# A graph network of four layers on one core: one gathered tile in fifty-six is fetched row by row from SyncE in the first and last layer

## The chip, the cores and the metric

The kernel runs on one core of a Trainium2 chip. The metric is the device time of one execution in microseconds. Engines are named as the profile names them: PE is TensorE, DVE is VectorE, ACT is ScalarE, POOL is GpSimd, SP is SyncE (it only issues transfers and waits; its rows carry SPq, the queue of instructions that issue DMAs). A change of 0.2% is about what a measurement of this kernel can tell from none.

## What is computed

There are 6250 nodes with 128 features, and 100000 edges sorted by their destination. Each of four layers reads the row of every edge's source node, makes a message of it and sums the messages by destination. Cut to what matters here:

```python
x = layernorm(x + segment_sum(edge_weight[:, None] * x[src], dst))          # layer 0
x = layernorm(x + gat(x, src, dst, ...))                                    # layer 1: attention
x = layernorm(x + mlp_messages(x, src, dst, edge_attr_64, ...))             # layer 2
# layer 3
nsum = segment_sum(x[src], dst)
h_neigh = where(deg > 0, nsum / max(deg, 1), 0)
x = layernorm(x + 3 * (att_low * relu(fs + fn) + att_high * relu(fs - fn) + att_mlp * identity))
```

Layers 0 and 3 do nothing to a row but weigh it (layer 0) and sum it. The change is in these two.

## The kernel before

**Tiles.** 128 edges are a tile and four tiles a quad (`TQ = 4`, 512 edges). There are 196 quads in a layer (`NQ`). A quad's rows lie in one of 14 places of a ring in SBUF (`RING = 14`, `quad_rows`, line 217): places 0 to 6 in `g`, places 7 to 13 in `nodes` (layers 0 to 2) or `work` (layer 3). Quad i has place i mod 14. A turn of the ring is 14 quads.

**POOL** gathers: for each tile one indirect DMA reads 128 rows of 512 bytes, at the row numbers that `srct` holds (line 582). It does this quad after quad, and before every fourth quad i it waits until the first i - 10 quads of the layer are done (line 579), so it is 10 to 14 quads ahead at most.

**PE** sums a quad (`sum_ranks`, line 737): four products of a tile's rows with its one-hot matrix, into one of four PSUM banks. The last product raises `partial_done`. In layer 3 PE waits for the next quad's gathers ahead of a quad's last product (line 757); in layer 0 a product of a histogram (`count`, line 765) carries this wait.

**DVE** waits for `partial_done`, adds the bank to its window of `acc` (line 1504) and builds the one-hots of a later quad (line 1517 in layer 3). **ACT** then clears the bank (line 1100) and raises `banks_cleared`, for which PE waits four quads later.

**SP** has a program of its own, in order. In layer 0 it waits for 42 quads, stores the scan's penalties and clears three tables (lines 440 to 453), and then waits for `hist_dve` (line 455), the end of the histogram. In layer 3 it has loaded what the layer's end needs (lines 525 to 527) and waits in `load_degrees(1)` and `load_blocks` for that end. In layers 1 and 2 it issues four window loads for each quad (line 499). A transfer whose address is computed while the kernel runs takes its row number from a register that `loaded_values` (line 373, its instruction is on line 375) loads from SBUF, up to 16 at a time. `load_blocks` (line 479) is of this kind: 128 rows to 128 rows with an instruction for the address ahead of each transfer.

Of the kernel before, what the change touches and what calls it, by code (L numbers as in the profile page):

```python
# [44 lines left out]
P = 128  # L45
HC = D // HEADS
TQ = 4
# [34 lines left out]
PE_QUADS, DVE_QUADS, SP_QUADS = 4, 7, 4  # L82
FULL_TILES = -(-EDGES // P)
# [5 lines left out]
def gnn_program(nc, x, src_e, dst_t, prev_t, next_t, dst_e, last_row, weight_e, rel_t,  # L89
# [4 lines left out]
    with ExitStack() as ctx:  # L94
# [22 lines left out]
        iota_i = sb("iota_i", [P, P], I32)  # L117
        iota_ci = sb("iota_ci", [P, 1], I32)
# [174 lines left out]
        gathered = [sem(f"gathered{s}") for s in range(RING)]  # L293
        partial_done, partial_copied, banks_cleared = (sem(n) for n in ("partial_done", "partial_copied", "banks_cleared"))
# [65 lines left out]

        def quad_gathered(l, i):

            tiles = TQ * ((NQ // RING) * l + i // RING + 1)
            if i % RING == RING - 1:
                tiles -= (TQ - LAST_TILES) * (l + (i == NQ - 1))
            return 16 * tiles
# [41 lines left out]
        def _(sp):  # L408
# [45 lines left out]

            sp.wait_ge(hist_dve, 3)
# [73 lines left out]
            load_node_ranks(2 * NBAT + 1)  # L529
            load_degrees(1)  # L530
# [11 lines left out]
        def _(pool):  # L542
# [28 lines left out]
            def gather_quads(l, table):  # L571

                rows_used, before = ((partial_done, FILLS), (weighted, 2), (expanded[2], WRING), (partial_done, FILLS + 3 * NQ))[l]
                if l == 0:
                    pool.wait_ge(src_in, 16)
                    pool.sem_inc(pool_step, 1)
                for i in range(NQ):
                    if i % GATHER_QUADS == 0 and i + GATHER_QUADS > RING:
                        pool.wait_ge(rows_used, before + i + GATHER_QUADS - RING)
                        pool.sem_inc(pool_step, 1)  # L580
                    for t in range(tiles_of(i)):
                        pool.indirect_dma_start(  # L582
                            quad_rows(l, i)[:, t, :], None, table,
                            bass.IndirectOffsetOnAxis(srct[:, i * TQ + t:i * TQ + t + 1].bitcast(U32), 0),
                        ).then_inc(gathered[i % RING], 16)
# [102 lines left out]
        def _(pe):  # L688
# [48 lines left out]
            def sum_ranks(l, rows_of, rows_ready):  # L737
# [3 lines left out]
                def stage(n, q):  # L741
# [13 lines left out]
                    for t in range(TQ):  # L755
                        if t == TQ - 1 and l == 3 and i + 1 < NQ:
                            pe.wait_ge(gathered[(i + 1) % RING], quad_gathered(l, i + 1))
                        last = mm(to[:, bass.ds(off[t], P) if t else slice(0, P)], rows_of(l, q, t), onehot[:, r, t, :], start=t == 0, stop=t == TQ - 1)
# [1566 lines left out]
```

## Time and profile before

| what | value |
|---|---|
| median of 3 runs | 6145.45 us (6145.33 to 6150.76) |
| span of the profiled execution, first to last instruction | 6105.3 us |
| what lies around the span in a timed run, by the difference | 40.2 us |
| PE, DVE, ACT, POOL busy | 52%, 41%, 16%, 53% |
| layer 0, first to last DVE add | 83 to 1194 us |
| layer 3, first to last DVE add | 4850 to 5979 us |

The profile gives no timed value of the profiled execution but its span; the median is set beside it. POOL's busy time leaves out about 0.3 us of issue between two gathers. A wait of an engine is shown in square brackets at the row that ended it, with what released it; "remote" is a release that the profile ties to no instruction close by.

### The profile page before, as it was taken

Reading aid. Unit: us, or ns where it says so; the run is one execution under the profiler, and the core shown is the slowest. Engines: PE = TensorE matmul, PEld = TensorE weight load, DVE = VectorE, ACT = ScalarE, POOL = GpSimd, SP = SyncE. Lnnn points to the kernel's source line nnn. Section 1 sums busy time; section 2 is a strip of 40 time slices with the busy share of each in tenths; the row PEclk is TensorE's granted clock in tenths of the full one; section 3 lists DMA queues with packets and bytes.
Section 4 is the critical chain, followed back from the end, with each engine's and each line's share of the span. In section 5 each row is a group of like instructions: output and inputs, shape, how many; then the busy total and the mean of one; then the engine's idle time right before and its main releaser. Section 6 shows DMA issues by size and latency. Waiting matters only on the chain.

```text
span 6105.3 us, 52726 instructions
## 1 busy us (share of the span) xinstructions
PE 3148.5 (52%) x17147; PEld 2593.6 (42%) x17150; DVE 2498.6 (41%) x4988; ACT 968.1 (16%) x2133; POOL 3211.4 (53%) x3332
## 2 busy tenths in 40 slices
PE   3443444436656566565535565565567334433336
PEld 2333333335545455454424555455556323323324
DVE  5554555634433334333533333333334522322228
ACT  0000000122211112111111111111111301111115
POOL 6666666364544444444364544444443366666662
PEclk8555555677777777777757777777778655666557
DMA  3141111134444444444233333333333211111112
GB/s 87 45 134 44 46 46 46 45 94 123 127 117 122 114 124 120 117 122 111 71 95 97 98 100 97 93 101 93 100 98 84 69 47 46 44 46 45 46 45 70
DMA packets 601180, 514.20 MB, mean 84 GB/s; under 512 B 99694, under 2 KB 532781, under 8 KB 600910
## 3 DMA queue, kind: packets, MB, share of 16 engines
q0 software_dynamic: 105248, 216.15, 13.9%
q10 hardware_dynamic: 210704, 154.61, 9.6%
q1 hardware_dynamic: 284958, 140.08, 8.4%
q8 instruction: 142, 2.33, 0.2%
q14 instruction: 128, 1.05, 0.1%
HBM read 410.93 MB, written 91.26 MB: 82 GB/s over the span
## 4 chain that ended last, share of the span: by engine, by line
another core or an unknown queue 37%; PE 24%; DVE 16%; issue 13%; ACT 5%; ACTq 2%; DVEq 1%; POOL 1%; DMA 1%; SPq 0%; POOLq 0%
PE bank L690 22%; DVE acc L1504 4%; DVE work L1542 3%; PE bank L695 2%; DVE bank L1527 2%; DVE quads L1517 1%; ACT acc L1092 1%; DVE quads L1529 1%; DVEq L375 1%; ACTq L1126 1%; ACT quads L1251 1%; ACTq L1121 1%; ACT quads L1219 1%; ACTq L1129 0%
## 5 line engine op out<-in xcount | busy, mean ns | idle before, releaser
L690 PE MATMUL bank<-quads,work 128*128 128x128 f32 x3920 | 656.2, 313 | 919.5 <-issue 589.3
L690 PEld LDWEIGHTS bank<-quads,work 128*128 128x128 f32 x3920 | 599.3, 223 | 1078.1 <-issue 731.7
L1504 DVE TENSOR_TENSOR acc<-bank,acc 128x512 f32 x588 | 403.2, 686 | 1323.2 <-remote 1063.4
L1100 ACT COPY bank<-zeros 128x384 f32<-128x384 f32 x588 | 283.4, 483 | 2104.6 <-DVE acc L1504 1423.0
L582 POOL DMA_INDIRECT g<-xl,srct x392 | 377.2, 962 | 450.4 <-DVE msg L1828 332.4
L582 POOL DMA_INDIRECT g<-a_src,srct x392 | 377.6, 963 | 442.6 <-PE bank L690 324.6
L582 POOL DMA_INDIRECT nodes<-xl,srct x390 | 374.1, 959 | 380.5 <-DVE msg L1828 265.3
L582 POOL DMA_INDIRECT nodes<-a_src,srct x390 | 374.1, 959 | 358.1 <-PE bank L690 232.7
L1913 DVE TENSOR_TENSOR msg<-bank,b_b 128x512 f32<-128x512 f32 x196 | 135.6, 692 | 994.9 <-PE bank L690 557.5
L582 POOL DMA_INDIRECT g<-x,srct x392 | 371.2, 947 | 240.7 <-issue 116.4
L690 PE MATMUL bank<-quads,g 128*128 128x128 f32 x1568 | 351.9, 393 | 282.7 <-issue 182.1
L690 PE MATMUL bank<-w_s,quads 128*128 128x128 f32 x1568 | 277.7, 331 | 421.9 <-ACT quads L1251 331.2
L582 POOL DMA_INDIRECT g<-in_x,srct x392 | 372.9, 951 | 216.4 <-issue 116.6
L582 POOL DMA_INDIRECT work<-x,srct x390 | 372.5, 955 | 194.5 <-issue 116.3
L582 POOL DMA_INDIRECT nodes<-in_x,srct x390 | 370.4, 950 | 187.2 <-issue 116.0
L690 PEld LDWEIGHTS bank<-quads,g 128*128 128x128 f32 x1568 | 309.2, 292 | 306.2 <-issue 258.8
L690 PEld LDWEIGHTS bank<-w_s,quads 128*128 128x128 f32 x1568 | 237.4, 232 | 444.8 <-ACT quads L1251 340.5
L690 PE MATMUL bank<-work 128*49 128x128 bf16 x784 | 117.9, 301 | 523.3 <-DVE work L1542 393.5
L1251 ACT ACTIVATE quads<-bank,b1c 128x512 f32<-128x512 f32 x196 | 134.9, 688 | 1376.3 <-remote 844.5
L690 PE MATMUL bank<-quads,msg 128*128 128x128 f32 x1568 | 241.9, 304 | 211.0 <-issue 114.2
L1815 DVE TENSOR_TENSOR_SCAN bank<-work,bank 32x128 f32<-32x128 f32 x196 | 81.5, 416 | 597.4 <-ACT tops L1224 452.1
L690 PEld LDWEIGHTS bank<-work 128*49 128x49 bf16 x784 | 70.5, 143 | 590.3 <-DVE work L1542 439.1
(377 smaller groups left out, 6082.1 us busy)
## 6 DMA issues: line engine op xcount, KB each, us to landing
partial<-acc ACTq DMA_DIRECT2D x196, 288.0 KB
work<-local_rank ACTq DMA_DIRECT2D x392, 128.0 KB
work<-xr_by_rank SPq DMA_DIRECT2D x784, 64.0 KB
work<-b_by_rank SPq DMA_DIRECT2D x784, 64.0 KB
work<-in_rel_t ACTq DMA_DIRECT2D x196, 128.0 KB
g<-acc SPq DMA_DIRECT2D x126, 64.0 KB, 1.9
g<-in_x,srct POOLq DMA_INDIRECT x392
scan_penalties<-work SPq DMA_DIRECT2D x14, 448.0 KB
```

What stands on the lines that cost most here:

```text
L375: _, values = nc.values_load_multi_w_load_instructions(table[0:1, first:first + count], engines=[engine], min_val=0, max_val=top, skip_run ...
L582: pool.indirect_dma_start(quad_rows(l, i)[:, t, :], None, table, bass.IndirectOffsetOnAxis(srct[:, i * TQ + t:i * TQ + t + 1].bitcast(U32) ...
L690: return nc.tensor.matmul(to, lhsT, rhs, start=start, stop=stop, skip_group_check=True)
L695: return nc.tensor.matmul(to, src, ident[0:k, 0:k], start=start, stop=stop, is_transpose=True, skip_group_check=True)
L1092: nc.scalar.copy(part_s[:, r, :, :].rearrange("p (h t) f -> p h (t f)", h=2), both_sums[:, :, 0:2 * ROWW]).then_inc(partial_copied, 1)
L1100: nc.scalar.copy(partial_bank(l, i)[:, P:QE].rearrange("p (t e) -> p t e", e=P), zeros[:, 0:P].unsqueeze(1).broadcast_to([P, TQ - 1, P])). ...
L1251: nc.scalar.activation(hid[:, r, :], bank[r][:, :], ACT.Relu, bias=b1c[:, 0:1]).then_inc(hidden_ready, 1)
L1504: v.tensor_tensor(window, partial_bank(l, q)[:, :], window, ALU.add).then_inc(partial_copied, 1)
L1527: v.tensor_tensor(equal, *every_tile(P, i, LRANK), ALU.is_equal).then_inc(slots_equal, 1)
L1542: v.tensor_tensor(hilo1[:, to], iota_ps.unsqueeze(1).unsqueeze(1).broadcast_to(shape), hilo[:, i * TQ:(i + 1) * TQ, :].unsqueeze(3).broadc ...
L1815: v.tensor_tensor_scan(fwd, pen[:, s, 0, :], alpha, -BIG, ALU.add, ALU.max).then_inc(scan_ahead, 1)
L1913: v.tensor_tensor(to, bank[2 + r][:, :].rearrange("p (t f) -> p t f", f=D), b2_b[:].unsqueeze(1).broadcast_to([P, TQ, D]), ALU.add).then_i ...
```

## The change

In layer 0 from the fifth turn of the ring on (10 turns) and in layer 3 from the second on (13 turns), the fourth tile of the quad in place 6 is no longer gathered by POOL. SP fetches its 128 rows with 128 plain transfers of 512 bytes each. The row numbers come 64 at a time from the input `src_e` into two halves of the first row of `iota_i`, and from there 16 at a time into registers of SP. SP issues a tile's first row when the quad that held the place before is done. PE waits for the rows, by a semaphore of their own, ahead of that tile's product. The layer-0 part stands in SP's program ahead of the wait for `hist_dve`, the layer-3 part ahead of `load_degrees(1)`.

```diff
@@ -80,6 +80,7 @@
 ONEHOT_LEAD = 5
 GATHER_QUADS = 4
 PE_QUADS, DVE_QUADS, SP_QUADS = 4, 7, 4
+ROW_TURNS, ROW_PLACE, ROW_TILE, ROW_WORDS = {0: range(4, NIT), 3: range(1, NIT)}, 6, TQ - 1, 16
 FULL_TILES = -(-EDGES // P)
 LAST_TILES = FULL_TILES - (NQ - 1) * TQ
 NO_RANK = 255.0
@@ -115,6 +116,7 @@
         iota_row = sb("iota_row", [P, P])
         iota_col = sb("iota_col", [P, 1])
         iota_i = sb("iota_i", [P, P], I32)
+        row_ids = iota_i[0:1, :].rearrange("o (s e) -> o s e", e=P // 2)
         iota_ci = sb("iota_ci", [P, 1], I32)
         tri = sb("tri", [P, P])
         trieq = sb("trieq", [P, P])
@@ -291,6 +293,7 @@
         sel_ready, flips_done, rows_copied, sums_done, sums_read = (
             sem(n) for n in ("sel_ready", "flips_done", "rows_copied", "sums_done", "sums_read"))
         gathered = [sem(f"gathered{s}") for s in range(RING)]
+        rows_in, row_ids_in = {l: sem(f"rows_in{l}") for l in ROW_TURNS}, [sem(f"row_ids_in{s}") for s in range(2)]
         partial_done, partial_copied, banks_cleared = (sem(n) for n in ("partial_done", "partial_copied", "banks_cleared"))
         partial_stored = [sem(f"partial_stored{r}") for r in range(2)]
         onehot_ready, slots_equal, scan_ahead, bias_added = (
@@ -358,12 +361,22 @@
 
             return LAST_TILES if i == NQ - 1 else TQ
 
+        def by_rows(l, i):
+
+            return l in ROW_TURNS and i % RING == ROW_PLACE and i // RING in ROW_TURNS[l]
+
+        def indirect_tiles(l, i):
+
+            return [t for t in range(tiles_of(i)) if not (by_rows(l, i) and t == ROW_TILE)]
+
         def quad_gathered(l, i):
 
-            tiles = TQ * ((NQ // RING) * l + i // RING + 1)
-            if i % RING == RING - 1:
-                tiles -= (TQ - LAST_TILES) * (l + (i == NQ - 1))
-            return 16 * tiles
+            return 16 * sum(len(indirect_tiles(m, j)) for m in range(l + 1)
+                            for j in range(i % RING, NQ if m < l else i + 1, RING))
+
+        def rows_landed(l, i):
+
+            return 16 * P * (i // RING - ROW_TURNS[l][0] + 1)
 
         def states(b):
             if isinstance(b, int):
@@ -452,6 +465,35 @@
                              zeros[:, 0:D].unsqueeze(1).broadcast_to([P, XROWS // P, D])).then_inc(zeroed, 16)
             sp.wait_ge(rows_saved, 16 * (2 + 2 * CH))
 
+            def fetch_rows(l, table):
+
+                pieces = [(m, n, half) for m in ROW_TURNS for n in ROW_TURNS[m] for half in range(2)]
+
+                def load_ids(k):
+                    m, n, half = pieces[k]
+                    tile = (n * RING + ROW_PLACE) * TQ + ROW_TILE
+                    with nc.allow_non_contiguous_dma(reason="64 single words"):
+                        sp.dma_start(row_ids[:, k % 2, :], src_e[half * P // 2:(half + 1) * P // 2, tile:tile + 1].rearrange(
+                            "p o -> o p")).then_inc(row_ids_in[k % 2], 16)
+
+                for k, (m, n, half) in enumerate(pieces):
+                    if m != l:
+                        continue
+                    i = n * RING + ROW_PLACE
+                    if k == 0:
+                        load_ids(0)
+                    if k + 1 < len(pieces):
+                        load_ids(k + 1)
+                    sp.wait_ge(row_ids_in[k % 2], 16 * (k // 2 + 1))
+                    if half == 0:
+                        sp.wait_ge(partial_done, FILLS + NQ * l + i + 1 - RING)
+                    for first in range(0, P // 2, ROW_WORDS):
+                        ids = loaded_values(mybir.EngineType.SP, row_ids[:, k % 2, :], first, ROW_WORDS, NPAD - 1)
+                        for p, row_id in enumerate(ids, half * P // 2 + first):
+                            sp.dma_start(quad_rows(l, i)[p:p + 1, ROW_TILE, :], table[bass.ds(row_id, 1), :]
+                                         ).then_inc(rows_in[l], 16)
+
+            fetch_rows(0, x)
             sp.wait_ge(hist_dve, 3)
             sp.dma_start(nlr_d, nlr_s[:]).then_inc(tables_kept, 16)
             sp.dma_start(rdeg_d, hist[:, 7, :]).then_inc(tables_kept, 16)
@@ -527,6 +569,7 @@
             load_degrees(0)
             load_node_ranks(2 * NBAT)
             load_node_ranks(2 * NBAT + 1)
+            fetch_rows(3, x3_d)
             load_degrees(1)
             for b in range(1, NBAT):
                 load_blocks(2 * NBAT + b)
@@ -578,7 +621,7 @@
                     if i % GATHER_QUADS == 0 and i + GATHER_QUADS > RING:
                         pool.wait_ge(rows_used, before + i + GATHER_QUADS - RING)
                         pool.sem_inc(pool_step, 1)
-                    for t in range(tiles_of(i)):
+                    for t in indirect_tiles(l, i):
                         pool.indirect_dma_start(
                             quad_rows(l, i)[:, t, :], None, table,
                             bass.IndirectOffsetOnAxis(srct[:, i * TQ + t:i * TQ + t + 1].bitcast(U32), 0),
@@ -755,6 +798,8 @@
                     for t in range(TQ):
                         if t == TQ - 1 and l == 3 and i + 1 < NQ:
                             pe.wait_ge(gathered[(i + 1) % RING], quad_gathered(l, i + 1))
+                        if t == ROW_TILE and by_rows(l, i):
+                            pe.wait_ge(rows_in[l], rows_landed(l, i))
                         last = mm(to[:, bass.ds(off[t], P) if t else slice(0, P)], rows_of(l, q, t), onehot[:, r, t, :], start=t == 0, stop=t == TQ - 1)
                     last.then_inc(partial_done, 1)
                 return stage
```

Of the line numbers in the rows of the changed program below: POOL's gathers are now on line 625, PE's products on line 733, SP's row transfers on line 493, its register loads on line 388 and its loads of row numbers on line 476.

On SP, from the clearing of the tables in layer 0 on (`iota_i<-in_src_e` is a load of 64 row numbers, `TENSOR_LOAD` a load of registers, `ISA` the computation of an address). Before:

```order
42 L451 DMA xr_by_rank<-zeros 6400x1x128
43 L451 DMA b_by_rank<-zeros 6400x1x128
44 L456 DMA node_local_rank<-nlr_s 49x128 [waits hist_dve,rows_saved]
45 L457 DMA reciprocal_degree<-hist 49x128
46 L465 DMA work<-node_local_rank 128x896 [waits tables_kept]
```

and now:

```order
44 L476 DMA iota_i<-in_src_e 1x64x1 [waits rows_saved]
45 L476 DMA iota_i<-in_src_e 1x64x1
46 L388 TENSOR_LOAD iota_i [waits partial_done,row_ids_in0]
47 L493 ISA
48 L493 DMA g<-in_x 1x128
```

From one tile's first register load (row 46) to the next one's there are 266 instructions: 128 pairs, 8 register loads and 2 loads of row numbers. The store of `node_local_rank` now stands behind ten such tiles.

On POOL, ahead of quads 60 to 63 of layer 0 there is one wait and then sixteen gathers; one of them, quad 62's fourth, is gone, and the place of the wait is the same.

On PE, quad 62 of layer 0, between two groups of products of the histogram. Before:

```order
673 L690 ISA
674 L690 MATMUL bank<-quads,g 128x128
675 L690 ISA
676 L690 MATMUL bank<-quads,g 128x128
677 L690 ISA
678 L690 MATMUL bank<-quads,g 128x128
```

and now:

```order
673 L733 ISA
674 L733 MATMUL bank<-quads,g 128x128
675 L733 ISA
676 L733 MATMUL bank<-quads,g 128x128
677 L733 ISA [waits rows_in0]
678 L733 MATMUL bank<-quads,g 128x128
```

The fourth product waits for `rows_in0`; nothing else on PE moved.

## Rows read from the trace of the kernel before

**Rows 1.** The page: its first line.

```profile
span 6105.3 us, 52726 instructions
```

**Rows 2.** Windows of layers 0 and 3: stretch, length, busy (x instructions), PE clock, DMA.

```profile
84.00:1190.00 1106.00, 485.84 (x2304) 392.79 (x2304) 614.26 (x822) 94.10 (x194) 695.37 (x734) 0.54 0.21 56
4840.00:5980.00 1140.00, 436.24 (x1831) 345.38 (x1832) 311.74 (x547) 139.70 (x303) 746.65 (x784) 0.60 0.17 46
```

**Rows 3.** Waits of POOL: us in total, times, longest; one row of many.

```profile
POOL work L582 <- remote: 77.9, 13, 8.7
```

**Rows 4.** Timeline of POOL in layer 3: start, length, instruction, idle before.

```profile
5033.65 0.95 POOL L582 DMA_INDIRECT work<-x,srct  x1 [0.31 <-issue]
5043.10 0.95 POOL L582 DMA_INDIRECT work<-x,srct  x1 [8.49 <-remote]
```

**Rows 5.** Timeline of DVE and PE in the same place of layer 3.

```profile
5013.51 0.69 DVE L1504 TENSOR_TENSOR acc<-bank,acc 128x512 f32 x1 [17.50 <-remote]
...
5014.77 2.08 PE L690 MATMUL bank<-quads,work 128*128 128x128 f32 x8 [16.84 <-issue]
...
5035.91 0.69 DVE L1504 TENSOR_TENSOR acc<-bank,acc 128x512 f32 x1 [20.98 <-remote]
...
5042.26 0.69 DVE L1504 TENSOR_TENSOR acc<-bank,acc 128x512 f32 x1 [4.86 <-remote]
...
5044.92 0.68 DVE L1504 TENSOR_TENSOR acc<-bank,acc 128x512 f32 x1
```

**Rows 6.** Windows, gathers alone (POOL), then DVE adds alone, of layer 3 until 5036.

```profile
4838.00:5036.00 198.00, 136.94 (x144) 0.55 0.18 48
...
4840.00:5036.00 196.00, 15.25 (x23) 0.55 0.18 48
```

**Rows 7.** Windows, DVE adds (L1504) alone: turns from place 6 to place 6.

```profile
360.91:437.65 76.74, 9.59 (x14) 0.50 0.17 44
...
1096.87:1166.38 69.51, 9.61 (x14) 0.55 0.15 39
...
4929.67:4994.59 64.92, 9.63 (x14) 0.63 0.17 46
...
5575.83:5638.72 62.89, 9.63 (x14) 0.66 0.18 47
...
5901.42:5965.90 64.48, 9.63 (x14) 0.63 0.18 46
```

**Rows 8.** SP's instructions by line: min/median/max ns; then its timeline.

```profile
L479 SPq DMA_DIRECT2D g<-acc x126: 305/518/1514, 1194.1 to 6025.1; - x126
...
DMA to landing us min/median/max: 1.8/1.9/3.3
...
L375 SPq TENSOR_LOAD <-rank x98: 698/976/1002, 1307.3 to 4689.8; - x98
...
5993.10 4.37 SPq L479 DMA_DIRECT2D g<-acc  x7
...
2004.23 1.79 SPq L499 DMA_DIRECT2D work<-xr_by_rank  x4
...
30.36 0.29 SPq L430 DMA_DIRECT2D b_x<-in_b_self  x1
30.70 1.33 SPq L430 DMA_DIRECT2D b_x<-in_b_id  x1
```

**Rows 9.** Waits of SP: us in total, times, longest.

```profile
SPq L455 <- DVEq L1703: 845.6, 1, 845.6
```

## The prediction

> **What bounds the kernel now.** I read the page, the windows of the four layers, the waits of POOL, and then the timelines of POOL, DVE and PE in layer 3. The span is 6105.3 us [rows 1] and the median of the timed runs 6145.45, 40.2 more; the sum below is made against the span and carried to the median unchanged. In layers 0 and 3 no engine is full: POOL is busy for 695 of 1106 us and for 747 of 1140 (the fifth pair of a row), PE for less than half, and the transfers take 0.17 to 0.21 [rows 2]. But POOL's gathers stand 1.25 us apart from start to start, 0.95 of work and 0.30 of issue [rows 4], and 782 of them make 978 us of the roughly 1130 that such a layer takes. The rest is waits of POOL for quads that are not done: 77.9 us in 13 waits where the next gather goes into `work`, which is layer 3 alone [rows 3], and more ahead of the other places.
>
> Who is late in those waits is the odd part, and the reader should see it before the sum. By 5036 us POOL had issued 144 gathers of layer 3, which is quads 0 to 35, and DVE had added 23 quads, 0 to 22 [rows 6]. PE had multiplied quad 25 at 5014.77 (it is the quad whose bank comes free after the add of quad 21 at 5013.51), yet DVE adds quad 25 only at 5044.92, and quads 22 and 23 at 5035.91 and 5042.26 after idle times of 20.98 and 4.86 us "remote" [rows 5]. So the rows were there, PE was done, and the notice of it reached DVE and POOL late. POOL stopped after the gather of 5033.65 (end 5034.60) and went on at 5043.10 [rows 4]; the notices all came in within that pause. Nothing in the rows says why. What matters is the order: POOL works until its ring is full, stops, some 4 to 8 us later the late quads arrive together, and it goes on. Data never is what PE waits for, and still the layer's time is POOL's gathers plus such pauses, each of which begins when POOL stops. A gather less then ends the layer one gather sooner.
>
> **The change, part by part.**
>
> *Removed.* 10 gathers in layer 0 and 13 in layer 3, at 1.25 us [rows 4]: 12.5 + 16.3 = 28.8 us.
>
> *Added on SP, for a tile.* The trace has no transfer of one row at a computed address, so I bound it. One row at a fixed address: 0.29 us, and 0.34 from its start to the next start (30.36 to 30.70) [rows 8]. The computed address needs an instruction ahead of the transfer. Between two transfers of L479, which have it, there is 0.64 - 0.52 = 0.12 us (worked out below); between the two without it 0.05; it adds 0.08. That a DRAM address is in a register costs nothing more: four window loads of 128 rows take 1.79 us, 0.47 apart, though they move 128 times as much [rows 8]. This gives 0.42 us a row. The far end is the 128-row transfer with both ends in SBUF and the same address instruction: seven take 4.37, (4.37 - 0.52) / 6 = 0.64 apart [rows 8]. The near end is 0.36, if the one-row issue is a little shorter still. I take 0.42, nearest to the one-partition row: 128 x 0.42 = 54 us. Eight register loads of 16 words at 0.98 [rows 8]: 8 us. Two loads of row numbers at about 0.45: 1 us. The last row lands 1.9 us after its issue [rows 8]: 2 us. Together **65 us a tile**, from 57 (0.36) over 76 (0.50) to 93 (0.64).
>
> *How much time there is.* SP may start when the quad 14 earlier is done, which it learns when DVE does; the rows are needed one turn later. The turns from place 6 to place 6 are 76.74 (the first) to 69.51 (the last) in layer 0, ten in (1166.38 - 360.91) = 805 us, so 80.5 on average; in layer 3 64.92 (the first), 62.89 (the shortest), 64.48 (the last), thirteen in 5965.90 - 4929.67 = 1036 us, 79.7 on average [rows 7]. With 65 us, layer 0 never waits, and layer 3 is 0 to 3 us late in its short turns (62.89, 64.48, 64.92 and one more like them). Lateness there is covered: POOL is 10 to 14 quads, 50 to 70 us of gathers, ahead of the quad in question and stops only when that lead is used up. Only the last short turn has seven quads left behind it to hide in, so I charge 3 us at the end of layer 3 and 1 for pauses of POOL that shift against the late quads.
>
> *Who is queued behind SP's waits.* In layer 0 SP sat in one wait of 845.6 us [rows 9] that ends with the layer; the ten tiles lie in it, and the tables behind them are wanted at its end. In layer 3 SP has nothing else before the layer's last add. If this cover were gone (tiles over 80 us), the end of layer 0 would wait for tables and blocks too.
>
> *Added elsewhere.* PE gets one more wait ahead of 23 products, priced with the lateness above. On the transfer engines 2944 rows of 512 bytes take the place of the same bytes; at 0.17 busy nothing is felt.
>
> Sum: -28.8 + 3 + 1 = -24.8, so 6105.3 - 24.8 = 6080.5 of span and 6145.45 - 24.8 = **6120.6 us**.
>
> *A rule against the change.* In the trace two one-row issues cost 0.29 and 1.33 us [rows 8]; the second fell into a jam behind large weight loads. The Trainium skill (DMA: Bandwidth & Descriptors, "Why a DMA increments its semaphore by 16 and not by 1") says that a transfer from SP whose pattern has one element uses one engine, and that the issuing sequencer writes the other 15 increments itself. By that rule the extra writes are already in the 0.29 us. They would make the sum no larger, but all 128 rows of a tile would stand in one engine's ring. No row here shows how many engines such a transfer takes.
>
> **The rivals.**
>
> *SP is just too slow.* If a row costs 0.50 us (the 0.09 by which the DMA instruction of L479, 0.518, exceeds a fixed one of 0.43 added to mine) and register loads a little over 1 us, a tile takes 76 to 80. Then with PE's and DVE's 3 us a turn is 79 to 83, as long as the average now (80): the gain is used up and the short turns push back. Time: 28.8 gained, 23 turns of 0 to 3 us and 10 to 20 us of spoilt short turns lost, 6130 to 6175. For it: the L479 row. Against it: the one-row issues.
>
> *SP bounds both layers* (the other side). One mechanism: at 0.64 us a row a tile takes 93, and a turn can't be shorter than tile plus PE and DVE, 96, while 80 is what it is now; (96 - 80) x 22 turns = 350 us, 6495. It decides from about 77 us a tile, 0.51 a row. At 0.57 a row the same sum gives 84 + 3, +150, about 6300. For it: SP's only transfer with this very pair of instructions costs 0.64. Against it: that one moves 128 rows between 128 partitions.
>
> *The rows come one after the other.* All rows of a tile on one engine, each finished before the next: 128 x 1.9 = 243 us a tile, (246 - 80) x 22 = 3650 us more. Against it: the 126 transfers of L479 land after 1.9 us though they are issued 0.64 apart [rows 8], so an engine has several under way.
>
> *The gather wasn't the limit.* If the late notices follow a clock of their own, POOL reaches its full ring 1.25 us sooner and waits 1.25 us longer: 6140 to 6150. For it: PE never waited for rows, and two successive adds stand 22.4 us apart with PE idle [rows 5]. Against it: the pauses end after POOL stops, and the two layers last as long as POOL's gathers plus pauses.
>
> **How the numbers follow.** Forecast (6110 to 6133, tiles up to 72 us): 0.52. Gather not the limit: 0.13. Just too slow: 0.15, of which 0.04 within 0.2%. SP bounds: 0.16. One after the other: 0.04. So faster 0.52, same 0.17, slower 0.31. The forecast alone ranges from 6110 to 6133. The range of 8 in 10 must reach through the second and third case and the lower part of the fourth: 6112 to 6240.
>
> **What would show it.** In the changed profile: row transfers of SP about 0.42 us apart and a tile in 62 to 68 us; the turns of layer 0 about 1.3 us shorter, those of layer 3 too; waits of POOL as many and as long as before; PE's waits for `rows_in` below 5 us each. SP idle between tiles means there is slack; SP without a pause, and turns as long as its tiles, means the third paragraph of rivals. The prediction is wrong if a row costs over 0.5 us, or if POOL's waits grow by what its gathers lose.

## The result, and the profile after

The changed kernel takes 6972.59 us (median of 4 runs, 6947.83 to 6987.85), the kernel before 6148.10 beside it (4 runs, 6145.33 to 6159.71): 1.1349 times as long, 95% interval 1.1311 to 1.1386. The forecast was 6120.6 in a range of 6112 to 6240; the time lies 733 us above its upper end.

The first line of the page of the changed kernel answers to [rows 1], three windows to [rows 2], with layers 1 and 2 as the middle one:

```profile
span 6963.4 us, 61800 instructions
```

```profile
84.00:1520.00 1436.00, 462.81 (x2300) 376.07 (x2300) 614.88 (x809) 92.14 (x191) 684.39 (x724) 0.55 0.16 43
1520.00:5170.00 3650.00, 2133.83 (x12640) 1780.36 (x12643) 1403.06 (x3149) 631.58 (x1436) 1681.22 (x1732) 0.75 0.40 104
5170.00:6834.00 1664.00, 391.33 (x1831) 319.25 (x1831) 334.99 (x616) 159.61 (x351) 737.27 (x772) 0.57 0.12 33
```

The middle is as long as ever. All that is lost is lost in the two layers with row tiles, and there no engine does more than before: POOL is busy for 684 and 737 us, as it was. Next the two heads of the chain that ended last, and what TensorE, POOL and VectorE waited for (us in total, times, longest):

```profile
another core or an unknown queue 24%; SPq 23%; issue 22%; PE 19%; DVE 5%; ACT 4%; ACTq 2%; DMA 1%; DVEq 1%; POOL 0%; POOLq 0%
SPq L493 19%; PE bank L733 17%; SPq L388 3%; PE bank L738 2%; ACT acc L1137 1%; DVE work L1587 1%; ACT quads L1296 1%; ACTq L1171 1%; ACTq L1166 1%; DVE acc L1549 1%; ACT quads L1264 1%; ACTq L1174 0%; DVE bank L1572 0%; ACT tops L1269 0%
```

```profile
DVE acc L1549 <- PE bank L733: 1289.6, 73, 67.3
POOL g L625 <- PE bank L733: 1200.8, 48, 49.4
...
PE bank L733 <- DMA g<-x: 834.1, 13, 69.8
DVE acc L1549 <- remote: 757.3, 79, 24.8
...
PE bank L733 <- DMA g<-in_x: 499.7, 10, 58.8
```

SyncE's queue, 0% of this chain before, is now 23% of it. TensorE waits for all 23 row tiles, 58 us for each (1333.8 / 23), and POOL waits behind TensorE with a full ring (1200.8 us ahead of places in `g`, where it was 353.8 before). Now L493, the row transfers, in layer 0 and in layer 3 (duration of one in ns, least, median and most; first and last start):

```profile
L493 SPq DMA_DIRECT2D g<-in_x x1280: 1/213/1405, 371.5 to 1505.7; - x183
...
L493 SPq DMA_DIRECT2D g<-x x1664: 1/220/1402, 5292.3 to 6819.2; - x185
```

The ten tiles of layer 0 fill 1134 us, the thirteen of layer 3 fill 1527, with only some 3 us from the end of one tile to the start of the next. Before, the turns from place 6 to place 6 took 805 and 1036 us [rows 7]; counted to the add of the last row quad (VectorE at 1507.92 and 6821.55) they now take 342 and about 493 us more, which is 835 of the 858 us between the two spans. The first two tiles, each with POOL's gathers in the same stretch:

```profile
L493 SPq MOVE g<-in_x x128: 1/29/1053, 371.4 to 496.3; - x128
L493 SPq DMA_DIRECT2D g<-in_x x128: 2/213/1389, 371.5 to 496.4; - x128
L493 SPq FUSED_REGOPS  x127: 1/37/722, 372.3 to 496.3; - x127
```

```profile
L625 POOL DMA_INDIRECT g<-in_x,srct x37: 940/944/947, 371.4 to 471.1; - x37
L625 POOL DMA_INDIRECT nodes<-in_x,srct x28: 940/944/947, 391.9 to 437.4; - x28
```

```profile
L493 SPq MOVE g<-in_x x128: 2/29/723, 500.3 to 606.8; - x128
L493 SPq DMA_DIRECT2D g<-in_x x128: 2/213/724, 500.3 to 606.9; - x128
L493 SPq FUSED_REGOPS  x127: 3/37/1123, 500.7 to 606.7; - x127
```

Read the three numbers of a row together. The medians, 213, 29 and 37 ns, are those of a row that takes 0.40 us, the forecast's price. But the largest are 0.7 to 1.4 us, and not for transfers alone: a MOVE between registers is stretched as well. The tiles take 125 and 107 us, not 65. The timeline of SyncE at three places of the first tile shows when (start, us, count):

```profile
377.43 5.11 SPq L493 DMA_DIRECT2D g<-in_x  x12
...
402.14 8.40 SPq L493 DMA_DIRECT2D g<-in_x  x3
...
484.00 4.97 SPq L493 DMA_DIRECT2D g<-in_x  x13
```

The windows around them (the fifth pair is POOL's, with its count of gathers):

```profile
377.00:382.00 5.00, 1.43 (x8) 1.20 (x9) 4.86 (x8) 0.96 (x2) 2.89 (x4) 0.50 0.11 29
401.00:416.00 15.00, 0.74 (x2) 0.57 (x2) 0.00 (x0) 0.00 (x0) 11.34 (x13) 0.50 0.20 53
484.00:494.00 10.00, 0.00 (x0) 0.00 (x0) 0.00 (x0) 0.00 (x0) 0.00 (x0) 0.50 0.00 1
```

In the first of the three stretches POOL has just begun to gather again (4 gathers in 5 us) and twelve rows still take 5.11 us, 0.43 each; in the second it has gathered for long, and SyncE issues a row each 3 us; when POOL has stopped, 13 rows take 4.97 us, 0.38 each. The first theory was therefore: **POOL's gathers hold SyncE, whose own work for a tile is about 63 us, by 1 us for each gather in its time**. (The experiments below confirm the hold; what the 1 us is made of comes out only with the increments.) Its rivals: rows queue up in one DMA engine; the transfers' increments or bytes cost; SyncE merely lacks throughput over the layer; the row transfers slow everybody else.

### The profile page after: what moved, and what is told of

Its sections match the earlier page's. It is cut to its first block, busy times and chain, and to the rows that moved or that the text cites. A ratio compares the mean times of both kernels' runs of the same rounds, so it can differ in the third digit from the quotient of the medians.

```text
span 6963.4 us, 61800 instructions
## 1 busy us (share of the span) xinstructions
PE 3072.3 (44%) x17147; PEld 2542.1 (37%) x17150; DVE 2501.0 (36%) x4988; ACT 966.9 (14%) x2133; POOL 3179.6 (46%) x3309
## 4 chain that ended last, share of the span: by engine, by line
another core or an unknown queue 24%; SPq 23%; issue 22%; PE 19%; DVE 5%; ACT 4%; ACTq 2%; DMA 1%; DVEq 1%; POOL 0%; POOLq 0%
SPq L493 19%; PE bank L733 17%; SPq L388 3%; PE bank L738 2%; ACT acc L1137 1%; DVE work L1587 1%; ACT quads L1296 1%; ACTq L1171 1%; ACTq L1166 1%; DVE acc L1549 1%; ACT quads L1264 1%; ACTq L1174 0%; DVE bank L1572 0%; ACT tops L1269 0%
## 5 line engine op out<-in xcount | busy, mean ns | idle before, releaser
L733 PE MATMUL bank<-quads,work 128*128 128x128 f32 x3920 | 620.6, 305 | 623.5 <-ACT acc L1137 327.4
L733 PEld LDWEIGHTS bank<-quads,work 128*128 128x128 f32 x3920 | 577.2, 218 | 775.1 <-issue 403.6
L733 PE MATMUL bank<-msg,quads 128*128 128x144 f32 x1568 | 297.7, 343 | 2.5 <-ACT acc L1137 2.5
```

Source lines behind the costliest of these rows:

```text
L733: return nc.tensor.matmul(to, lhsT, rhs, start=start, stop=stop, skip_group_check=True)
```

## The experiments

**The removed gathers alone.** The two calls of `fetch_rows` and TensorE's wait for `rows_in` are gone, the gathers stay away.

```
-            fetch_rows(0, x)
...
-            fetch_rows(3, x3_d)
...
-                        if t == ROW_TILE and by_rows(l, i):
-                            pe.wait_ge(rows_in[l], rows_landed(l, i))
```

> The 23 gathers are left out and nothing takes their place: SyncE fetches no row, TensorE waits for none, and the 23 tiles keep the rows of the turn before, so the output differs from the reference. It prices what is removed, by itself. If POOL's gathers set the two layers (the prediction's step): 23 x 1.25 = 28.8 us less than the kernel before, 6115 to 6125 us beside 6148. If the gather is not the limit (its rival): 6140 to 6155, and POOL's waits longer by what its gathers lose.

Measured: 6121.59 us beside 6167.19, ratio 0.9924 (0.9902 to 0.9946). The gathers are a limit, and 23 of them are worth 47 us (33 to 60), 2.0 each, more than the 1.25 of their pace. The 6121.59 lies in the range that was expected, but by luck: that range was reckoned from 6148, and the kernel before took 6167.19 beside this run.

**Every second turn.** (The count that TensorE waits for follows.)

```
-... {0: range(4, NIT), 3: range(1, NIT)} ...
+... {0: range(4, NIT, 2), 3: range(1, NIT, 2)} ...
```

> Every second turn only: 5 tiles in layer 0 and 7 in layer 3, 12 of the 23. In the changed kernel the rows of a tile take SyncE 89 to 125 us, and a turn lasts as long as its tile plus some 4 us, where it lasted 80 us before. Theory 'a tile misses its own turn': the place comes free one turn ahead of the product that needs it, so every tile is late by the same 30 to 40 us whether SyncE rests a turn afterwards or not: 12/23 of the 825 us lost, about +430, 6500 to 6600 us. Rival 'SyncE lacks throughput over the layer': 160 us for each tile of 115 suffice, 6130 to 6160 us.

Measured: 6620.33 beside 6167.19, ratio 1.0730 (1.0696 to 1.0764), 450 us for 12 tiles, 37.5 each; in the changed kernel 36 each (824.5 / 23, by the medians). A turn of rest after each tile gives nothing back. What fails is the deadline of one turn, not throughput over the layer.

**The same transfers beside all gathers.** All tiles are gathered; SyncE's rows (127 of a tile) go to a tile that nobody reads, and TensorE doesn't wait for them.

```
-                            sp.dma_start(quad_rows(l, i)[p:p + 1, ROW_TILE, :], table[bass.ds(row_id, 1), :]
+                            if p == 0:
+                                continue
+                            sp.dma_start(iota_i[p:p + 1, :].bitcast(F32), table[bass.ds(row_id, 1), :]
```

> All 782 gathers of both layers are back on POOL, TensorE waits for no rows, and SyncE issues the same row transfers beside them (127 of each tile, into a tile that nobody reads). It shows the transfers' own price and their pace while POOL is never held up by them. Theory 'POOL's gathers slow SyncE': the kernel takes as long as before, 6140 to 6165 us, and SyncE's tiles take longer than in the changed kernel, 125 to 180 us each, since POOL pauses less. Rival 'the row transfers slow POOL, TensorE or the notices': gathers further than 1.25 us apart, and 6200 us or more. Rival 'SyncE's pace does not depend on POOL': tiles of 61 us as in its clean stretches, or 110 as now.

Measured: 7034.65 beside 6167.19, ratio 1.1411 (1.1367 to 1.1455). The time was missed by almost 900 us, and the tiles came out long, 125 to 180 us being expected: the first four, beside gathers, take 171 to 187 us each in layer 0 and 203 to 264 in layer 3. A tile has 127 transfers here, so a row of 128 reaches into the next tile. The transfers of its second tile, POOL's gathers in that tile, and the transfers of a tile that SyncE works off after POOL is done with the layer:

```profile
L500 SPq DMA_DIRECT2D iota_i<-in_x x128: 2/213/727, 535.4 to 709.5; - x128
```

```profile
L633 POOL DMA_INDIRECT g<-in_x,srct x60: 942/947/953, 534.6 to 709.2; - x60
L633 POOL DMA_INDIRECT nodes<-in_x,srct x56: 942/947/948, 547.1 to 675.5; - x56
```

```profile
L500 SPq DMA_DIRECT2D iota_i<-in_x x128: 212/213/257, 1213.1 to 1276.5; - x128
```

From one tile's start to the next it is 174 us with 116 gathers, and 63 with none; (174 - 63) / 116 = 0.96 us a gather, (125 - 63) / 65 = 0.95 in the changed kernel. POOL does not suffer: its gathers keep 0.947 us. The lost time is SyncE's backlog at the end of each layer, behind which the tables stand: the last tile of layer 0 ends at 1526 us, the layer's last add on VectorE was at 1228; in layer 3 it is 6877 against 6350, and the longest idle time ahead of a weight load of TensorE is 524.7 us. That is the "cover gone" which the forecast named and did not price.

**Rows at fixed addresses**: `table[row_id:row_id + 1, :]` with constants, no register loads, one instruction a row.

> The row transfers go to fixed rows of the table, so a row is one instruction of SyncE, without the two register instructions ahead of it and without the register loads; the 23 tiles hold other rows, so the output differs from the reference. In the changed kernel the three instructions of a row take about 0.7 us each, all alike, while POOL gathers. Theory 'each instruction of SyncE pays': a row costs about 0.7 to 1 us then and 0.3 otherwise, a tile 50 to 80 us, and the kernel 6120 to 6250 us. Rival 'each transfer pays (its descriptors or its increments)': a row still costs 2 to 3 us while POOL gathers, a tile 95 to 115 us, and the kernel 6700 to 6970 us.

Measured: 6195.57 beside 6167.19, ratio 1.0052 (1.0023 to 1.0081), inside the 6120 to 6250 of the first theory. A tile takes 65 to 91 us, its own work being 128 x 0.29 = 37. The second tile of it:

```profile
L493 SPq DMA_DIRECT2D g<-in_x x128: 2/248/1396, 461.0 to 535.5; - x128
```

Just as many transfers, a third of the instructions, and nearly all the loss is gone: it does not go by transfers. That each instruction is held for itself this run alone does not show, since a tile's own work is shorter by 25 us too; the count further down does. And even 37 us of work do not fit into a turn without a trace: TensorE still waits 245 us in all for rows.

**Sixteen pieces of 32 bytes**, meant to let a row go over sixteen engines.

```
-... quad_rows(l, i)[p:p + 1, ROW_TILE, :], table[bass.ds(row_id, 1), :]
+... quad_rows(l, i)[p:p + 1, ROW_TILE, :].rearrange("o (s e) -> o s e", s=16),
+    table[bass.ds(row_id, 1), :].rearrange("o (s e) -> o s e", s=16)
```

> The changed kernel, with each row cut into 16 pieces of 32 bytes in the transfer's pattern, so that it can go over sixteen DMA engines and not one. Theory 'SyncE's issue and POOL's gathers take turns' (a tile took 63 us with POOL silent, and about 1 us more for each gather in its time): the transfers' shape matters little, tiles of 100 to 130 us, 6900 to 7100 us. Rival 'all rows stand in one engine's ring, or SyncE writes 15 increments itself' (the rule cited in the prediction): tiles of 60 to 75 us, 6120 to 6250 us.

Measured: 6990.49 beside 6162.77, ratio 1.1355 (1.1307 to 1.1403), the changed kernel's own. But the run does not test what it was made for: the pieces lie side by side, and in the program each row is still one element of 512 bytes. Its queue in a pause of POOL, 480 to 490 us:

```profile
q1 hardware_dynamic: 44, 0.01, 0.5%
g<-in_x SPq DMA_DIRECT2D x22, 0.5 KB
```

22 rows are 44 packets, one of 512 bytes with the row and one of 4 bytes for each, just as in the changed kernel (44 for 22 from 484 to 494 us), where sixteen pieces would be over 350. So this is the changed kernel once more, on another chip. The two packets say that a row goes over one engine. Whether that matters to the hold, the increments below say, not this run.

**Three register additions in place of each transfer**, beside all gathers.

```
-                            sp.dma_start(...).then_inc(rows_in[l], 16)
+                            for step in range(3):
+                                sp.reg_add(spin, spin, 1)
```

> All gathers are back on POOL and SyncE fetches no row: in the place of each row transfer it runs three register additions, with the same waits, number loads and register loads, and TensorE waits for no rows. Theory 'any instruction of SyncE is held while POOL gathers': the additions take 0.7 us or more each in such stretches, though no transfer is issued, and a tile of SyncE lasts over 100 us; the kernel then takes over 6500 us, since the tables of layer 0's end stand behind the tiles, as they did beside the gathers. Theory 'only SyncE's transfers are held, and the register instructions only queue behind them': 0.03 to 0.05 us each throughout, a tile under 30 us, and the kernel as before, 6145 to 6165.

Measured: 6165.04 beside 6162.77, ratio 1.0018 (0.9995 to 1.0041). This run tells nothing about registers: nobody uses the sum, the program holds none of the additions and no register load either. What is left is a control: the waits and the loads of row numbers cost nothing.

**Three increments of a semaphore in place of each transfer**, beside all gathers, which stay in the program (`sp.sem_inc(rows_in[l], 1)`).

> All gathers are back on POOL; in place of each row transfer SyncE runs three increments of a semaphore of its own (the three register additions tried before are not in that program: it holds none of them). TensorE waits for no rows. Theory 'any instruction of SyncE is held while POOL gathers': increments that take 0.7 us and more in stretches of gathers, 8832 of them, a tile of 384 in over 150 us there, and the tables of layer 0's end late: over 6500 us. Theory 'only transfers and what stands behind them': a tile of 384 increments in 10 to 30 us throughout, 6145 to 6175 us.

Measured: 6381.84 beside 6132.50, ratio 1.0414 (1.0383 to 1.0444). The increments of the second tile (378 of its 384 stand on this line, so the row reaches six into the next), POOL's gathers in it, and the increments of a tile after POOL's last gather:

```profile
L494 SPq EVENT_SEMAPHORE  x384: 1/17/1409, 482.5 to 621.7; - x192
```

```profile
L625 POOL DMA_INDIRECT nodes<-in_x,srct x56: 942/947/948, 484.8 to 604.0; - x56
L625 POOL DMA_INDIRECT g<-in_x,srct x38: 943/947/957, 482.3 to 614.0; - x38
```

```profile
L494 SPq EVENT_SEMAPHORE  x384: 17/17/28, 1227.5 to 1252.4; - x192
```

384 increments take 25 us alone and 139 beside 94 gathers, (139 - 25) / 94 = 1.2 us a gather. No transfer is among them, so neither the rows' engine and its ring nor their bytes are needed for the hold. The forecast of over 6500 us was too high, since a tile's own work is 25 us here and less backlog is left at a layer's end.

Why 1.2 here, 0.96 with rows, and with fixed addresses (75 - 37) / 51 = 0.75? Count what SyncE starts in 32 us in which POOL gathers without a pause (26 or 27 gathers): the changed kernel from 384 to 416 us, the fixed addresses in the same stretch, and the increments from 386 to 418:

```profile
L493 SPq DMA_DIRECT2D g<-in_x x11: 7/691/1389, 384.0 to 414.0; - x11
L493 SPq FUSED_REGOPS  x11: 5/698/718, 385.2 to 415.4; - x11
L493 SPq MOVE g<-in_x x10: 3/15/700, 385.2 to 412.6; - x10
```

```profile
L493 SPq DMA_DIRECT2D g<-in_x x29: 3/698/709, 384.3 to 415.3; - x29
```

```profile
L494 SPq EVENT_SEMAPHORE  x31: 2/699/725, 385.9 to 417.6; - x31
```

These are 32, 29 and 31 instructions: **about one each us, whatever it does**, a third of a row, a whole transfer or an increment (over all such stretches of a layer 0.74 to 1.05 us each). In a pause of POOL a row's three take 0.40, a fixed transfer 0.29 and an increment 25 / 384 = 0.065. So each instruction is held for itself, and the price goes by the number of instructions. The "1 us a gather" is a mean that follows from it: of each 1.25 us beside gathers SyncE loses what it does not need for the one or two instructions that pass, which is more the cheaper they are.

**64 of the 128 rows**, and **32 of them**: `enumerate(ids[::2], ...)` and `enumerate(ids[::4], ...)`.

> SyncE fetches 64 of the 128 rows of each of the 23 tiles (the others keep what the turn before left, so the output differs). By the model of a tile, 63 us for 128 rows plus 1 us for each gather in its time: 64 rows take 32 us (8 register loads stay, 36) plus some 40 gathers, 65 to 85 us. That is just a turn: 6150 to 6300 us. Rival 'what is late is not the number of rows but the first of them': 6900 us as in the changed kernel.

Measured: 6328.26 beside 6162.77, ratio 1.0279 (1.0236 to 1.0321). Tiles of 59 to 97 us, with 29 to 63 gathers in each, some longer than the 65 to 85 expected, and the time 28 us above the range; the second theory of that expectation is out.

> SyncE fetches 32 of the 128 rows of each of the 23 tiles (the others keep what was there, so the output differs). 64 rows took 59 to 97 us and cost 166 us against the kernel before. By the same model (0.40 us a row, 8 register loads of 1.25, and about 1 us for each gather in the meantime) 32 rows are 23 us of SyncE's own and some 25 to 35 gathers: 45 to 60 us, which lies inside a turn: 6100 to 6150 us, 0.993 to 1.0 of the kernel before. Rival 'the hand-over costs by itself, however few the rows': over 6200 us.

Measured: 6160.18 beside 6156.65, ratio 1.0008 (0.9988 to 1.0028). Tiles of 42 to 92 us. A quarter of the work costs nothing that can be measured, and yet the 47 us that the 23 missing gathers are worth are not there.

**Narrow gathers.** In the changed kernel POOL's gathers fetch 32 elements of each row after the first turn of the layer (`quad_rows(l, i)[:, t, 0:D // 4]`).

> The changed kernel, in which POOL's gathers of layers 0 and 3 fetch 32 of the 128 elements of a row after the first turn of each layer (128 rows of 128 bytes instead of 512; wrong rows, so the output differs). Theory 'what holds SyncE is the making of the gather's 128 row addresses': as the changed kernel, tiles of 105 to 125 us, 6900 to 7000 us. Rival 'what holds SyncE is the gather's traffic on the transfer engines': tiles of 65 to 85 us, 6150 to 6300 us.

Measured: 6976.44 beside 6132.50, ratio 1.1369 (1.1332 to 1.1405). A quarter of the bytes, the same time: not the traffic.

**Gathers of 64 rows** (`quad_rows(l, i)[0:few, t, :]`, `srct[0:few, ...]`).

> The changed kernel, in which POOL's gathers of layers 0 and 3 fetch 64 of the 128 rows after the first turn of each layer (the other 64 partitions keep old rows, so the output differs). Theory 'the number of row addresses made by POOL holds SyncE': about half the extra time of a tile, 63 + 0.5 us for each of 63 gathers, 90 to 100 us, 6500 to 6700 us. Rival 'each gather instruction holds it as one': tiles of 105 to 125 us, 6900 us and more.

Measured: 7025.01 beside 6132.50, ratio 1.1452 (1.1413 to 1.1491). The theory of row addresses falls. Its second tile, and the gathers in it:

```profile
L493 SPq DMA_DIRECT2D g<-in_x x128: 2/213/723, 500.2 to 609.0; - x128
```

```profile
L626 POOL DMA_INDIRECT nodes<-in_x,srct x28: 895/902/907, 509.6 to 546.5; - x28
L626 POOL DMA_INDIRECT g<-in_x,srct x19: 897/902/907, 506.0 to 570.1; - x19
```

47 gathers, as in the second tile of the changed kernel, and 109 us, against 107. A gather of half the rows takes POOL 0.90 us and not 0.94, and holds SyncE no less: it counts as one. What neither run varies is the number of packets: 47 gathers are 1504 packets, 32 each, whole, narrow or half.

**POOL computes in place of gathering.** After the first turn of both layers each gather becomes three operations of 128x128 on POOL, 1.21 us from one tile to the next; SyncE's 23 tiles stay.

```
+                        if filled(l, i):
+                            for step in range(3):
+                                made = pool.affine_select(out=quad_rows(l, i)[:, t, :], in_=ident[:], ...)
+                                if step < 2:
+                                    pool.drain()
+                            if t == indirect_tiles(l, i)[-1]:
+                                made.then_inc(quads_filled, 1)
+                            continue
```

> The changed kernel, in which POOL fills the tiles of layers 0 and 3 after the first turn of each by computing (three operations of 128x128, one after the other, about 1 us in all) and gathers nothing there, so the output differs. SyncE still fetches its 23 tiles of rows. Theory 'the hold comes from POOL's gathers': with POOL as busy as before but issuing no gather, SyncE's rows stand 0.40 us apart throughout, a tile takes 62 to 66 us. Rival 'the hold comes from POOL being busy': tiles of 100 us and more. The time is read only through the tiles: under 6250 us by the first, since the pace of POOL is about the same, 6800 and more by the second.

Measured: 5760.50 beside 6156.65, ratio 0.9363 (0.9326 to 0.9399). A tile's rows, and POOL's work in the same 62 us:

```profile
L504 SPq FUSED_REGOPS  x128: 37/37/42, 484.8 to 546.2; - x128
L504 SPq MOVE g<-in_x x128: 29/29/29, 484.9 to 546.2; - x128
L504 SPq DMA_DIRECT2D g<-in_x x128: 212/213/257, 484.9 to 546.3; - x128
```

```profile
L638 POOL TENSOR_SCALAR_AFFINE_SELECT g<-ident x81: 294/294/296, 509.0 to 541.8; 128x128 f32<-128x128 f32 x81
L638 POOL TENSOR_SCALAR_AFFINE_SELECT nodes<-ident x71: 294/294/296, 484.4 to 546.2; 128x128 f32<-128x128 f32 x71
```

POOL is as full as with gathers (398.5 us busy from 400 to 1000 us, 388.5 in the kernel before), and no instruction of SyncE is held any more: all 23 tiles take 61.2 to 62.3 us. It is the gathers. VectorE's waits in this run add a second finding:

```profile
DVE acc L1569 <- PE bank L753: 827.8, 268, 30.2
...
DVE acc L1569 <- remote: 52.7, 2, 38.0
```

Before, VectorE's adds had waited for a notice that came late ("remote") 102 times, 1063.4 us in all, and in the changed kernel still 757.3. Without gathers in the two layers it is 2 times and 52.7 us, while in layer 2, where the gathers stay, such waits of VectorE stay too (on `msg`, 388.4 us before, 377.6 here). The time, 396 us below the kernel before, comes from the two layers: a turn of theirs is now 65 to 68 us in place of 80, SyncE's tile and 3 to 7 us. POOL's faster filling explains 2 us of a turn, 55 x (1.25 - 1.21); that the rest is the late notices and POOL's pauses behind them is the reading that fits, not one that a run isolates.

**A buffer of its own, so no deadline of one turn.** Seven tiles, fetched into the spare tile while the turns before run; each can start when TensorE has used the one before.

```
-... {0: range(4, NIT), 3: range(1, NIT)} ...
+... {0: range(3, NIT, 3), 3: range(4, NIT, 4)} ...
+        row_ids = sb("row_ids", [1, 2, P // 4], I32)
+        spare = iota_i.bitcast(F32)
...
+                            sp.dma_start(spare[p:p + 1, :], table[bass.ds(row_id, 1), :]
...
+                        rows = spare[:] if t == ROW_TILE and by_rows(l, i) else rows_of(l, q, t)
```

> Seven tiles only (turns 3, 6, 9, 12 of layer 0 and 4, 8, 12 of layer 3), fetched into a buffer of their own, which is free as soon as TensorE has used the tile before, so that SyncE has three turns (240 us) for a tile in layer 0 and four (320) in layer 3. Beside unbroken gathers a tile took 174 to 189 us in layer 0 and 222 to 255 in layer 3. Theory 'the deadline of one turn is what fails': no wait of TensorE for rows, and the time of before less 7 gathers of 1.25 to 2 us, 9 to 14 us: 0.998 of the kernel before. Rival 'each tile costs, wherever it lies': 7/23 of 825 us, +250.

Measured: 6259.24 beside 6162.77, ratio 1.0164 (1.0130 to 1.0198). One tile was my mistake: SyncE reached the first only at 360.9 us, when TensorE wanted it:

```profile
PE bank L735 <- DMA iota_i<-in_x: 71.4, 1, 71.4
```

**The other six** (`range(6, NIT, 3)` in layer 0), and **the six gathers left out alone**:

> As the spare buffer with seven tiles, without the tile of turn 3 of layer 0: in that run TensorE waited 71.4 us for it, since SyncE came to it only at 360.9 us, after the work ahead of it in its queue, when it was wanted at once; the other six were never waited for. So six tiles: turns 6, 9, 12 and 4, 8, 12. If the turn's deadline is all that fails: no wait for rows at all, and the time of before less 6 gathers of 1.25 to 2 us, 0.996 to 1.001 of the kernel before. Rival 'each tile costs wherever it lies': over 1.005, some 4 us or more a tile.

Measured: 6144.23 beside 6132.50, ratio 1.0026 (1.0005 to 1.0047), with no wait for these rows.

> The six gathers of the kernel with the spare buffer are left out and nothing takes their place (the six tiles keep old rows, so the output differs). It parts the two halves of that result, 1.0026 (1.0005 to 1.0047) though TensorE never waited for a row. If 23 gathers are worth 46 us (33 to 60), six are worth 12 (9 to 16): 0.998 of the kernel before, and the row transfers of six tiles then cost about 28 us, some 5 a tile, without a wait for rows. Rival 'the gain of few gathers is lost in the pauses of POOL': 1.000, and the transfers cost nothing that can be measured.

Measured: 6153.18 beside 6156.65, ratio 0.9976 (0.9952 to 1.0001). The six gathers are worth 15 us (0 to 30, so perhaps nothing), the rows of six tiles cost all of it and more: 0.0050 between the two ratios, each against the kernel before on its own chip, 31 us, about 5 a tile (2 to 8). No version measured here that computes the reference beats the kernel before.

## Why the prediction was wrong

**The step that failed is "Added on SP, for a tile": 65 us, from 57 to 93.** Its sum was right for a silent POOL: a row takes 0.40 us (0.42 was forecast), a load of 16 registers 1.23 (0.98 was forecast), a tile 61 to 63. In the kernel it takes 89 to 125, about 112 on average, since 29 to 65 gathers lie in its time, and beside them only about one of its 392 instructions passes each us. This term, some 50 us a tile, is missing from the sum and from its range. The range was drawn from SyncE's prices in [rows 8]. The seven transfers at 5993.10 stand behind the layer's last gather. Around the four at 2004.23, 0.47 apart, and around the one-row issues of 0.29 us at 30.36 and 1.33 us at 30.70, POOL's rows in the kernel before are these:

```profile
1991.81 0.95 POOL L582 DMA_INDIRECT g<-xl,srct  x1 [0.30 <-issue]
2006.81 0.95 POOL L582 DMA_INDIRECT g<-xl,srct  x1 [14.05 <-DVE msg L1828]
```

```profile
30.07 0.94 POOL L582 DMA_INDIRECT g<-in_x,srct  x1 [0.30 <-issue]
31.32 0.95 POOL L582 DMA_INDIRECT g<-in_x,srct  x1 [0.31 <-issue]
```

The cheap four lie in a pause of POOL of 14.05 us. The issues at 30.36 and 30.70 both lie among gathers, which had begun at 13.98: the one of 0.29, from which the row's price came, is the last quick one. Three more one-row issues (`ab_b`, 0.5 KB each) at 34.92, 36.32 and 37.03 us last 0.71, 0.70 and 0.69 us, the very durations of the changed kernel, and the forecast left them out. It put the 1.33 us down to weight loads; these do run there, so this place alone decides nothing, but a look at POOL in the same microseconds would have shown the other candidate.

**The likeliest case lost to the rival "SP bounds both layers"**, to which it gave 0.16, 6495 us and the rule (tile + 3 - 80) x 22. With the measured 112 us that rule gives 35 x 22 = 770, 6915 us, 1% below the result. The mechanism of that rival is what happened; its tile was mis-sized, and the point of 77 us from which it decides was passed by every tile. That 6915 comes so near is in part luck, since the rule has no term for the pauses and notices that changed as well.

**"How much time there is" was sound**: a tile has one turn of 80 us. Every second turn confirmed it, tile by tile (37.5 us late each). "Lateness there is covered" by POOL's lead held only for the 0 to 3 us it spoke of: TensorE waited 58 us for each tile, the lead was used up, and POOL waited 1200.8 us behind TensorE.

**"Removed", 28.8 us, was right in sign and too small**: 47 us (33 to 60). That a gather less is also one less that holds the notices would explain the surplus, but no run shows it. The rival "the gather wasn't the limit" falls. In the changed kernel nothing of it shows, as SyncE sets the turn.

**"Nothing in the rows says why" the notices are late**: the run in which POOL computes points to it. The late notices and the held instructions of SyncE go away together, with the gathers.

**The rivals on the transfers themselves.** "One after the other" falls, since the tiles are steady at 61 us without gathers. The rule of one engine and fifteen extra increments (the Trainium skill, DMA: Bandwidth & Descriptors, "Why a DMA increments its semaphore by 16 and not by 1"): the packets agree with its one engine, 44 for 22 rows. As an objection to the change it falls too, since 22 rows pass in 10 us over that one engine when POOL is silent (484 to 494 us), and increments without any transfer are held as well; the run with sixteen pieces did not test it. "Just too slow" had the right direction for the wrong reason.

**What stays open.** Which path POOL's gathers share with SyncE's instructions and the engines' notices, the rows don't name, nor which part of a gather holds them; its bytes and its rows are out, its 32 packets are not. Every execution here was recorded by the profiler, so it can't be said whether the writing of the records has a part in it, and whether the hold is as strong without them. Nor is it shown how the row transfers cost some 5 us a tile where nothing waits for them; that they lengthen the same backlog, and so the notices, is only argued.

## What to carry to other kernels

An idle queue is not a free one. Price an instruction from rows that were taken beside the work that will run beside it, here a stretch of POOL's gathers, and not from its quiet moments. Before handing one gather of 1.25 us to another engine, count the instructions that replace it, and not their lengths: 392 took 61 us alone and 112 with gathers beside part of them, about 1 us for each that fell among gathers. And where notices come late for no visible reason, treat it as a loaded path and put nothing more on it.

## What the runs showed of the hardware that was not expected

- While POOL gathers without pause, SyncE's instructions are held, transfers, increments and register moves alike: 29 to 32 pass in 32 us, with durations of up to 0.70 us or twice that in place of 0.02 to 0.25. In the changed kernel, around the pauses of POOL over 12 us, the first held one comes 2 to 5 us after the gathers resume, and the last 0 to 5 us after they stop; at the start of the kernel before SyncE's first long issue comes 17 us after the first gather.
- Neither the bytes of a gather (512 or 128 a row: 1.1349 and 1.1369) nor its rows (128 or 64: 1.1452) take that away. 64 rows instead of 128 shorten the gather itself from 0.94 to 0.90 us only.
- POOL's computing, as busy as the gathers, holds nobody: 61.2 to 62.3 us for each of 23 tiles.
- VectorE's late notices ahead of its adds, 1063 us in the kernel before, shrink to 53 us when the two layers have no gathers; those on `msg` in layer 2, where the gathers stay, remain (388 and 378 us).
